# New order tables for the four engines of a decoder layer

## What was changed

Only the four tables change. No stage is added, left out or altered. GpSimd does `xb.0` ahead of `clear.17`, `clear.18` and `clear.19` right behind `select_b.0`, and `split_lo.13` behind `xb.7`; ScalarE does `split_hi.13` in front of `B1a.7`. VectorE does `low.2` and `low.3` earlier, `M1.1` and `M2.1` behind `low.4`, and `low.7` behind `C3.1`. TensorE's table follows, with its dummy matmuls (`warm`) elsewhere.

```diff
     "PE":
-        "warm.10 A2.0 warm.3 warm.7 warm.4 warm.13 A3.0 warm.11 A2.1 A3k.0 warm.5 warm.1 warm.6 warm.9 warm.0 A4a.0 "
-        "warm.8 A3.1 A4b.0 A2.2 A3k.1 warm.14 fold.16 A5.0 A2.3 A4a.1 B1a.0 A3.2 A4b.1 B1b.0 warm.12 warm.2 A3.3 "
-        "A2.4 warm.15 A5.1 A3k.3 B2.0 B1a.1 A2.5 C1.0 A4a.3 B1b.1 A3.4 C2.0 A4b.3 A2.6 C3.0 A3.5 B2.1 A5.3 A1.7 "
-        "A3k.5 C1.1 B1a.3 A4a.5 A2.7 B1b.3 C2.1 A4b.5 A3.6 A2.8 C3.1 B2.3 A5.5 A3.7 C1.3 A1.9 B1a.5 A4a.7 A2.9 C2.3 "
...
-        "A2.15 C1.12 B1a.13 A4a.14 B1b.13 A4b.14 A3.15 C2.12 A3k.15 B2.13 A5.14 A4a.15 C3.12 B1a.14 A4b.15 B1b.14 "
-        "C1.13 A5.15 C2.13 B2.14 B1a.15 C3.13 E1.12 B1b.15 C1.14 C2.14 B2.15 C3.14 C1.15 fill.0 E1.13 C2.15 C3.15 "
+        "warm.13 A2.0 warm.8 warm.6 warm.0 A3.0 warm.5 A2.1 A3k.0 warm.1 warm.7 warm.9 warm.4 warm.2 A4a.0 A3.1 A2.2 "
+        "A4b.0 A3k.1 warm.10 warm.15 fold.16 A2.3 A5.0 A4a.1 A3.2 warm.12 B1a.0 A2.4 A4b.1 B1b.0 A3.3 warm.14 "
+        "warm.11 warm.3 A2.5 A5.1 A3k.3 B2.0 B1a.1 A4a.3 A3.4 C1.0 B1b.1 A4b.3 C2.0 A3.5 A2.6 C3.0 B2.1 A5.3 A3k.5 "
+        "C1.1 A1.7 B1a.3 A4a.5 A3.6 B1b.3 A2.7 C2.1 A4b.5 A2.8 C3.1 B2.3 A5.5 A3.7 C1.3 B1a.5 A1.9 A4a.7 B1b.5 C2.3 "
...
+        "A2.15 C1.12 B1a.13 A4a.14 B1b.13 A4b.14 A3.15 C2.12 A3k.15 B2.13 A5.14 A4a.15 C3.12 B1a.14 A4b.15 C1.13 "
+        "B1b.14 A5.15 C2.13 B1a.15 B2.14 C3.13 B1b.15 C1.14 C2.14 B2.15 C3.14 E1.12 C1.15 E1.13 fill.0 C2.15 C3.15 "
     "ACT":
-        "cast.16 values.0 high.0 A3.0 values.1 high.1 bias.17 scale.18 A3.1 values.2 high.2 A5.0 values.3 high.3 "
-        "B1a.0 A3.2 B1b.0 A3.3 values.4 high.4 A5.1 fold.16 B2.0 B1a.1 values.5 high.5 B1b.1 C2.0 A3.4 values.6 "
-        "high.6 A3.5 B2.1 A5.3 A1.7 B1a.3 B1b.3 C2.1 split_hi.13 high.7 A3.6 values.8 high.8 B2.3 A5.5 A3.7 A1.9 "
-        "B1a.5 C2.3 B1b.5 A3.8 high.9 B2.5 A3.9 A5.7 A1.10 B1a.7 high.10 C2.5 B1b.7 A5.9 split_hi.14 B2.7 A3.10 "
-        "A1.11 B1a.9 high.11 C2.7 B1b.9 A3.11 B2.9 A1.12 A5.10 B1a.10 values.12 C2.9 high.12 B1b.10 A3.12 A1.13 "
...
+        "values.0 high.0 cast.16 A3.0 values.1 bias.17 high.1 scale.18 A3.1 values.2 high.2 fold.16 values.3 high.3 "
+        "A5.0 A3.2 B1a.0 values.4 high.4 B1b.0 A3.3 A5.1 values.5 high.5 B2.0 B1a.1 A3.4 B1b.1 C2.0 values.6 high.6 "
+        "A3.5 B2.1 A5.3 B1a.3 A1.7 B1b.3 C2.1 A3.6 high.7 values.8 high.8 B2.3 A5.5 A3.7 B1a.5 A1.9 B1b.5 C2.3 A3.8 "
+        "high.9 B2.5 A3.9 A5.7 A1.10 split_hi.13 B1a.7 high.10 split_hi.14 C2.5 B1b.7 A3.10 A5.9 B2.7 A1.11 B1a.9 "
+        "C2.7 high.11 B1b.9 A3.11 B2.9 A1.12 A5.10 B1a.10 values.12 high.12 C2.9 B1b.10 A3.12 A1.13 A5.11 B2.10 "
...
     "DVE":
-        "low.0 A3k.0 low.1 A4a.0 A4b.0 M1.0 M2.0 low.2 A3k.1 fold.16 A4a.1 low.3 A4b.1 M1.1 M2.1 low.4 A3k.3 C1.0 "
-        "A4a.3 low.5 C1b.0 A4b.3 M1.3 M2.3 C3.0 low.6 C4.0 C5.0 A3k.5 C1.1 A4a.5 rotate.7 C1b.1 A4b.5 low.7 M1.5 "
-        "M2.5 C3.1 C4.1 low.8 C5.1 C1.3 A4a.7 rotate.9 C1b.3 A4b.7 low.9 M1.7 M2.7 C3.3 C4.3 C5.3 C1.5 A4a.9 "
-        "rotate.10 A4b.9 low.10 M1.9 C1b.5 M2.9 C3.5 C4.5 C5.5 C1.7 rotate.11 A4a.10 low.11 A4b.10 C3.7 M1.10 M2.10 "
-        "C4.7 C5.7 A4a.11 C1.9 rotate.12 A4b.11 low.12 M1.11 C3.9 M2.11 C4.9 C5.9 A3k.12 rotate.13 C1.10 A4a.12 "
...
-        "C4.11 C5.11 split_gate.12 A3k.14 rotate.15 A4a.14 low.15 C1.12 A4b.14 M1.14 M2.14 A3k.15 A4a.15 C3.12 "
-        "A4b.15 M1.15 M2.15 C1.13 C4.12 D.12 C3.13 C4.13 C1.14 C3.14 E1.12 C4.14 D.13 C1.15 D.14 E1.13 C3.15 C4.15 "
-        "E1.14 D.15 E1.15",
+        "low.0 A3k.0 low.1 A4a.0 A4b.0 low.2 M1.0 M2.0 A3k.1 fold.16 low.3 A4a.1 A4b.1 low.4 M1.1 M2.1 A3k.3 low.5 "
+        "A4a.3 C1.0 C1b.0 A4b.3 M1.3 M2.3 C3.0 low.6 C4.0 C5.0 A3k.5 C1.1 C1b.1 A4a.5 rotate.7 A4b.5 M1.5 M2.5 C3.1 "
+        "low.7 low.8 C4.1 C5.1 C1.3 C1b.3 A4a.7 rotate.9 A4b.7 low.9 M1.7 C3.3 M2.7 C4.3 C5.3 C1.5 A4a.9 rotate.10 "
+        "A4b.9 C1b.5 low.10 M1.9 M2.9 C3.5 C4.5 C5.5 C1.7 rotate.11 A4a.10 low.11 A4b.10 C3.7 M1.10 M2.10 C4.7 C5.7 "
+        "A4a.11 C1.9 rotate.12 A4b.11 low.12 M1.11 M2.11 C3.9 C4.9 C5.9 A3k.12 rotate.13 C1.10 A4a.12 low.13 A4b.12 "
...
+        "C3.10 M1.12 M2.12 split_gate.12 C4.10 C5.10 A3k.13 C1.11 rotate.14 A4a.13 low.14 C3.11 A4b.13 M1.13 C4.11 "
+        "M2.13 C5.11 A3k.14 rotate.15 A4a.14 low.15 C1.12 A4b.14 M1.14 M2.14 A3k.15 A4a.15 C3.12 A4b.15 M1.15 M2.15 "
+        "C4.12 C1.13 C3.13 C1.14 D.12 C4.13 C3.14 D.13 C4.14 E1.12 C1.15 E1.13 D.14 C3.15 C4.15 E1.14 D.15 E1.15",
     "POOL":
-        "clear.17 xb.0 select_a.0 select_b.0 select_a.1 select_b.1 xb.1 rs_inner.0 xb.3 rs_after.0 select_a.3 "
-        "select_b.3 rs_inner.1 rs_after.1 select_a.5 select_b.5 rs_inner.3 split_lo.13 clear.18 rs_after.3 clear.19 "
-        "rs_inner.5 xb.5 xb.7 xb.9 rs_after.5 xb.10 rs_after.7 split_lo.14 rs_after.9 xb.11 rs_after.10 select_a.12 "
+        "xb.0 clear.17 select_a.0 select_b.0 clear.18 clear.19 select_a.1 select_b.1 rs_inner.0 xb.1 rs_after.0 xb.3 "
+        "select_a.3 select_b.3 rs_inner.1 rs_after.1 select_a.5 select_b.5 rs_inner.3 rs_after.3 rs_inner.5 xb.5 "
+        "xb.7 split_lo.13 xb.9 rs_after.5 xb.10 rs_after.7 split_lo.14 rs_after.9 rs_after.10 xb.11 select_a.12 "
         "select_b.12 rs_after.11 select_a.13 select_b.13 select_a.14 select_b.14 rs_after.12 select_a.15 select_b.15 "
         "rs_after.13 rs_after.14 rs_after.15 split_lo.15",
 }
```

## The program it belongs to

```
x = layernorm(x + self_attention(x))          # 16 query heads, 4 kv heads of width 8, causal, inner layernorm
x = layernorm(x + cross_attention(x, ctx))    # rmsnorm on the queries, 16 heads of width 8
x = layernorm(x + rope_block(x))              # rmsnorm, rope, causal attention, residual, then the experts:
#   h = rmsnorm(x); top 2 of 8 experts by a softmax router
#   sum over e of  w[e] * ((silu(h @ w1[e].T) * (h @ w3[e].T)) @ w2[e].T)
```

## Baseline

| | |
|---|---|
| median of 3 runs | 148.37 us (147.58 to 148.5) |
| the profiled execution | 147.51 us; span 145.8 us on core 3, the slowest |
| span and granted clock, core 2, core 5, core 6 | 143.9 us, 0.987; 145.4 us, 0.998; 143.7 us, 0.998 |
| busy share of the span | PE 90%, DVE 67%, ACT 56%, POOL 52% |
| PE busy, 104.1 to 138.2 us (experts) | 34.10 of 34.10 us |
| DVE L930 from Qb, 128x128, its four executions | 0.26, 1.29, 0.25, 0.26 us |
| DVE L954, 128x16, x12 | 348 ns mean; 0.17 or 0.18 us in most steps |

### Its profile

One profiled execution on the slowest core, in us unless ns is written; L12 is line 12 of the kernel. 1 busy time (PEld: TensorE's weight loads), 2 busy tenths in 40 slices (PEclk: granted clock), 3 DMA queues, 4 the chain that ended last, 5 costly groups with the idle time before them and its releaser, 6 DMA issues.

```text
span 145.8 us, 2721 instructions; the slowest of 8 cores (143.7 to 145.8 us)
## 1 busy us (share of the span) xinstructions
PE 130.8 (90%) x907; PEld 96.6 (66%) x907; DVE 97.8 (67%) x307; ACT 82.2 (56%) x178; POOL 75.2 (52%) x129
## 2 busy tenths in 40 slices
PE   6899999899949999899999988968999999999940
PEld 2467667566529788787845445436888888889930
DVE  5049857897995668969899978446286355424592
ACT  2675898679832797686685747833673234312100
POOL 8627836494978370740354807765430654463311
PEclk9999999999995999999999999999999999999995
DMA  2779998400002200000000000000000000000002
GB/s 78 146 145 156 325 272 276 111 1 0 0 0 77 64 8 4 0 0 4 2 0 0 4 0 2 0 0 0 4 0 0 0 0 4 0 0 2 0 0 72
DMA packets 6999, 6.41 MB, mean 44 GB/s; under 512 B 1159, under 2 KB 6730, under 8 KB 6730
## 3 DMA queue, kind: packets, MB, share of 16 engines
q1 hardware_dynamic: 6552, 5.95, 16.3%
q10 hardware_dynamic: 434, 0.30, 0.7%
HBM read 4.93 MB, written 0.26 MB: 36 GB/s over the span
## 4 chain that ended last, share of the span: by engine, by line
PE 66%; DVE 21%; issue 4%; ACT 3%; DMA 3%; POOLq 1%; POOL 0%; ACTq 0%; DVEq 0%
PE bank L722 9%; DVE negmax L948 8%; PE bank L672 5%; PE bank L676 5%; PE bank L673 5%; PE bank L578 5%; PE bank L606 4%; PE bank L624 4%; PE bank L636 3%; PE bank L577 3%; PE bank L602 3%; PE bank L470 3%; PE bank L619 3%; PE bank L551 3%; DMA mask_f<-mask_in 3%
## 5 line engine op out<-in xcount | busy, mean ns | idle before, releaser
L948 DVE TENSOR_REDUCE negmax<-bank 128x4 f32<-128x512 f32 x48 | 30.8, 683 | 3.2 <-PE bank L578 3.0
L848 ACT ACTIVATE PT<-bank 128x512 f32<-128x512 f32 x48 | 26.1, 597 | 9.7 <-PE bank L606 5.7
L1182 POOL TENSOR_SCALAR_AFFINE_SELECT PT<-PT 128x512 f32<-128x512 f32 x32 | 19.8, 643 | 11.2 <-ACT PT L848 11.0
L1109 DVE TENSOR_TENSOR G<-sg,bank 128x512 f32<-128x512 f32 x16 | 11.0, 687 | 16.4 <-PE bank L676 14.0
L886 ACT ACTIVATE sg<-bank 128x512 f32<-128x512 f32 x16 | 9.5, 597 | 18.8 <-PE bank L676 18.8
L741 ACT ACTIVATE Qs<-bank 128x512 fp32r<-128x512 f32 x24 | 14.3, 600 | 8.7 <-PE bank L587 4.8
L578 PE MATMUL bank<-KD,Qs 128*128 128x512 f32 x32 | 17.0, 581 | 0.0
L1203 POOL TENSOR_TENSOR rs_post<-rs_post,tab 128x2 f32<-128x2 f32 x8 | 5.7, 707 | 19.7 <-DVE rs_post L1019 19.7
L722 PEld LDWEIGHTS bank<-w_f,G 128*128 128x128 f32 x128 | 15.4, 191 | 0.6
L722 PE MATMUL bank<-w_f,G 128*128 128x128 f32 x128 | 15.4, 275 | 0.0
L672 PE MATMUL bank<-hT_hi,w_hi 128*128 128x512 f32 (+1 forms) x36 | 14.0, 390 | 0.0
(11 more groups left out here) (168 smaller groups left out, 287.8 us busy)
## 6 DMA issues: line engine op xcount, KB each, us to landing
w_f<-w_in SPq DMA_DIRECT2D x1, 2048.0 KB, 11.7
w_f<-w_in SPq DMA_DIRECT2D x1, 1024.0 KB, 15.0
KCD<-KC SPq DMA_DIRECT2D x16, 64.0 KB, 2.4
XLT<-xT_in SPq DMA_DIRECT2D x4, 64.0 KB, 3.3
CLT<-cT_in SPq DMA_DIRECT2D x4, 64.0 KB, 3.2
XL<-x SPq DMA_DIRECT2D x4, 64.0 KB, 4.2
out<-fin SPq DMA_DIRECT2D x4, 64.0 KB, 1.6
Wckv<-w_crosskv ACTq DMA_DIRECT2D x1, 128.0 KB, 4.1
```

The lines of the kernel that those rows point to most:

```text
L848: nc.scalar.activation(PT[turn(n)][c][:, :], bT[c % 2][:, :], ACT.Exp, scale=SCALE).then_inc(exp_done, 1)
L948: V.tensor_reduce(negmax[turn(n)][:, c, :], v3(bS[c % 2][:, :], P), AX.X, ALU.max, negate=True).then_inc(s_max, 1)
L1182: G_.affine_select(out=pt, in_=pt, pattern=[[0, 4], [1, P]], compare_op=ALU.is_ge, fill=0.0, base=0, channel_multiplier=-1).then_inc(causa ...
```

## A guess before measuring

From about 38 us the kernel was taken as bound by a VectorE-TensorE hand-over that GpSimd disturbs. 2.6 us of hold less 0.3 for new waits, plus part of the clock, gave 2.9: 148.4 - 2.9 = 145.5 us, between 143.8 and 147.3.

## Timing with the edit

New time over old: 0.9647, so faster.

The changed kernel takes 142.88 us (median of 4 runs, 142.82 to 143.15) beside 148.28 us for the kernel before (4 runs, 147.58 to 148.5): ratio 0.9647, 95% interval [0.9612, 0.9682], 5.4 us faster. The profiled execution took 142.82 us, with a span (first to last instruction) of 141.1 us on its slowest cores, 4 and 5.

The account below looks back on a forecast made before the run.

Parts of the forecast that it names:

- The hold, 1.04 + 1.53 = 2.6 us: From about 38 us, VectorE's `low.9` and `M1.7` wait until GpSimd's `split_lo.13` and `clear.18` end; 2.6 us to gain.
- The clock, "part of" 1.7 us: After TensorE's idle 2.2 of 2.9 us, granted clock about 0.6 for 4.3 us; up to 1.7 us, counted in part.
- The late core 5 as a limit: Core 5 lost no clock at the hand-over and is at 145.4 us because it starts late.
- 0.3 us for new waits: Moved clears overfill GpSimd's gap before `select_a.1` by 1.1 us, `split_lo.13` may delay `rs_after.5`; 0.3 us taken off the gain.
- The order of all other stages: New table order apart from the moved GpSimd work; the forecast sum had no term for it.
- The experts: The expert stage from 104 us on was forecast to stay as it is.
- The way to a slower kernel: Moved clears hold VectorE at `M1.1`, `M2.1` and first selects, `select_a.1` starts late: 149.7 us; slower by over 1%: 0.07.

## Afterwards

### Why the prediction was wrong in its size

The main cause of the gain is the one forecast. In the old order GpSimd split a weight chunk and cleared a buffer just where VectorE had two instructions on SBUF to do for TensorE's next stage, and VectorE was held until GpSimd ended. The subtraction took 1.29 us instead of 0.25 and the cast 1.71 instead of 0.17. Moving three entries of GpSimd's table alone (two clears and the weight split) took the median core from 145.1 to 141.6 us, 3.5 of the whole 4.3 us (145.1 to 140.8); putting them back into the changed kernel took it to 144.0 us.

The prediction was 145.5 us, within 143.8 to 147.3; measured were 142.88 us, a gain of 5.4 us where 2.9 were forecast. Two steps failed: the lower clock was counted only in part, and the new order of all other stages was put at nothing. With the clock in full and no new wait the sum would have been 2.6 + 1.5 = 4.1 us, 144.3 us and inside the range; the other 1.1 us takes it to 143.2 us and out of it. Point by point:

- **The hold, 1.04 + 1.53 = 2.6 us: right.** Core 2 of the kernel before, which kept full clock, took 10.3 us from the values matmul of step 5 to that of step 7; after the change the same stretch is 7.7 us: 2.6 us.
- **The clock, "part of" 1.7 us: mis-sized.** TensorE had been idle 2.2 of 2.9 us, then its granted clock was 0.6 for 4.3 us (the lower level is 1.2 GHz, half of 2.4). On core 3 the stretch took 11.8 us instead of the 10.3 us of core 2, so 1.5 us, and all of it came back: after the change the granted clock of that stretch is 1.00. The sum had about 0.6 us for it, because cores 2 and 6, which lost no clock, and the late core 5 seemed to cap the gain.
- **The late core 5 as a limit: misread.** The forecast took its start for something that the change would leave alone. It was another hold of the same kind, and the change takes it away. In the profiled execution of the kernel before, the first of the casts (`M1.0`) took 2.08 us on core 5, behind two clears in a row:

```profile
12.89 2.08 DVE L954 CAST T<-negmax 128x16 fp32r<-128x16 f32 x1
```

```profile
11.39 3.54 POOL L1222 MEMSET KCD<- 128x2048 f32 x2
```

  It ended at 14.97 us, 0.04 us behind the clears. On the other seven cores the second clear began later, behind a small transfer, and the cast took 0.35 us. In the new table `xb.0` stands ahead of that clear and waits for a later result of VectorE; the cast takes 0.17 us on all eight cores. That this hold is the whole of core 5's late start is read from the rows; no run moved `xb.0` alone.
- **0.3 us for new waits: did not come.** The two moved clears, 3.55 us in front of the next selects, delayed nothing: with only GpSimd's three entries moved, the values matmul of step 5 started at 38.3 to 38.8 us on the cores that started on time, as in the kernel before. The weight split, now later, held one small VectorE instruction for 0.65 us instead of 0.22, and TensorE worked without a gap from 46 to 52 us around it.
- **The order of all other stages: put at nothing.** Only the moved GpSimd work was taken as worth anything. From the values matmul of step 7 to the experts' first down projection the kernel became 1.1 us shorter on every core, 57.0 instead of 58.1 us. The new order from step 12 on, put in alone, gave 0.8 us of it. There three VectorE instructions of 0.2 us had been held for 0.3 to 0.4 us by GpSimd's selects, which the timeline before already showed, and two of these holds went. The other 0.3 us goes with the new order of the first twelve steps.
- **The experts: right** on core 3, 37.1 us both times from the first down projection to the end of its span. On core 5 of the changed kernel the clock fell to 0.96 between 103.3 and 135.3 us, and that core ends 0.7 us later than core 3.
- **The way to a slower kernel,** that the moved clears would hold the two stages that write the row maximum of step 1 (`M1.1` and `M2.1`) by their whole length, did not happen. `M2.1` ran from 19.01 to 19.56 us, while the selects lasted, and the clears began behind it at 20.06.

In sum on core 3: 2.6 us of hold, 1.5 us of clock, 1.1 us in the later steps and 0.2 us ahead make 5.4 us. The median core, which leaves late starts out, gained 4.3 us. The forecast was of the slowest core, and there luck has a share too: none of the four executions behind the 142.88 us had a late core. In a later measurement three of four had, and the median of the same kernel was 146.48 us beside 148.39 us for the kernel before.

On the hold itself, the Trainium skill ("SBUF — State Buffer", section "SBUF: two separate sides") says that GpSimd and VectorE share a pair of SBUF ports that is locked for the whole instruction, and that a VectorE instruction with two SBUF inputs waits only for a GpSimd one that reads SBUF. The traces fit both: the subtraction, with two SBUF inputs, ended at 41.28 us, 0.14 us behind the weight split, which reads SBUF, and 1.6 us before the end of the clear, which only writes; the cast waited for the clear. On the length they go further: with the clear cut into four memsets of 0.5 us in a row the cast was held over all four, and on core 5 from within one clear to the end of the next, not only over the one at hand, and there the measurement decides.

### What to carry to other kernels

Look in the timeline of every core for VectorE instructions on SBUF alone that take several times their usual time, and see whether their end falls on the end of a GpSimd instruction. Those on the critical hand-over to TensorE were worth their whole hold here, 2.6 us, and on five of eight cores the TensorE clock lost behind the gap on top, up to 1.5 us. Put GpSimd's long work where VectorE does not need it to end: here three names in a table were worth 3.5 us. Cutting the clear into pieces issued back to back did nothing for the cast. When forecasting, add up all the holds in the timeline, the short ones too, and before you take a late core for a limit, look in its trace for what made it late.

### What the runs showed that I had not expected

- Four memsets of 128x512 in a row, 1.92 us together, held a cast of 0.18 us to their end (1.82 us); one memset of 128x2048, 1.81 us, held it for 1.71 us. Two memsets of 128x2048 in a row held one for 2.08 us, from within the first to the end of the second. With 0.06 us between two such memsets, on core 0 of the run with only GpSimd's entries moved, the cast got in and took 0.34 us.
- One gap of TensorE cost more than itself: 2.2 us idle were followed by 4.3 us at a granted clock of about 0.6 on core 3, 1.5 us more; cores 2, 5 and 6 with the same gap kept the full clock. Why these three did is open. The clock also fell without a gap. Core 5 of the changed kernel, in the experts, TensorE busy 5.00 of 5.00 us and at full clock in the 4.7 us before 108 us (columns as above):

```profile
108.00:113.00 5.00, 5.00 (x32) 4.46 (x31) 2.05 (x5) 1.72 (x3) 2.78 (x3) 0.91 0.00 0
113.00:118.00 5.00, 5.00 (x29) 4.47 (x29) 1.92 (x3) 1.72 (x3) 2.24 (x2) 0.85 0.02 3
```

- A single core can lose 5 us at the start when a small transfer lands late. In one execution of the changed kernel VectorE of core 5 waited for the router's weights of 4 KB, and TensorE behind it:

```profile
19.33 0.29 DVE L1050 TENSOR_TENSOR b_rows<-bank,b_rows 128x128 f32<-128x128 f32 x1 [5.57 <-DMA gate_f<-gate_in]
```

```profile
gate_f<-gate_in SPq DMA_DIRECT2D x1, 4.0 KB, 9.1
```

The last number is the time from issue to landing, 9.1 us here and 4.1 us on core 0 of the same execution. That core's span was 145.8 us, core 0's 140.4 us. It is not bound to the new order: with only GpSimd's three entries moved, where the start is as in the kernel before, core 7 waited 5.07 us for the same transfer and its span was 148.6 us. What made the transfer late is open.
